# Fused attention block: batch 3's q and k projected earlier in the fill, batch 0's v later, image 2 read earlier, one semaphore per half image

## What was changed

q and k of batch 3 are projected behind unit 4 of phase -1 rather than unit 8. v of batch 0 is projected behind unit 1 of phase 0, after the first two exponential units. VectorE casts batch 3's second part behind unit 1 of phase 0 rather than at unit 8 of phase -1. The sync engine reads image 2 before the second shift load of batch 0. Each half of an image has its own semaphore, and TensorE waits for half 0 at unit 0 and for half 1 at unit 5 of the maxima. ScalarE's order and the ring follow.

```diff
--- before.py
+++ after.py
@@ -107,6 +107,7 @@
 
 ACT_BANKS, DVE_BANKS = 4, 3
 ACT_EXTRAS = {1: [("zq", -3)], 3: [("q", 4), ("k", 4)], 8: [("heads", -1), ("v", 1)]}
+ACT_FIRST = {-1: {3: [("q", 4), ("k", 4)]}, 0: {1: [("v", 0)], 3: [("q", 4), ("k", 4)], 8: [("v", 1)]}}
 DVE_EXTRAS = {1: [("out", -2)], 3: [("shift0", 1), ("ffn", -3)], 6: [("pv", -1)], 8: [("shift1", 1)]}
 
 
@@ -132,17 +133,17 @@
     return b + 1 + ahead, unit
 
 
-def ring_places(unit_of, extras):
+def ring_places(unit_of, extras, first={}):
 
     names = []
     for b in every_phase():
         for u in range(NU):
             names.append(unit_of(b, u))
-            names += [(what, b + ahead) for what, ahead in extras.get(u, ())]
+            names += [(what, b + ahead) for what, ahead in first.get(b, extras).get(u, ())]
     return {name: place for place, name in enumerate(n for n in names if real(n[1]))}
 
 
-ACT_AT = ring_places(lambda b, u: ("exp", b, u), ACT_EXTRAS)
+ACT_AT = ring_places(lambda b, u: ("exp", b, u), ACT_EXTRAS, ACT_FIRST)
 DVE_AT = ring_places(lambda b, u: ("max", *max_unit(b, u)), DVE_EXTRAS)
 
 
@@ -240,7 +241,7 @@
         x_loaded = [sem(f"x_loaded{i}") for i in range(RING)]
         xt_loaded = [sem(f"xt_loaded{i}") for i in range(XT_RING)]
         image_written = [sem(f"image_written{i}") for i in range(QK_RING)]
-        qk_loaded = [sem(f"qk_loaded{i}") for i in range(QK_RING)]
+        qk_loaded = [[sem(f"qk_loaded{s}_{i}") for i in range(QK_RING)] for s in range(2)]
         shift_loaded = [sem(f"shift_loaded{s}") for s in range(2)]
         stored = sem("stored")
         last_out = sem("last_out")
@@ -325,7 +326,8 @@
                 if b == 0:
                     wait_place(sp, act_emptied, ACT_AT, ("k", b))
                 if half == 0:
-                    wait_ring(sp, qk_loaded, b - QK_RING, 4, 4)
+                    for s in range(2):
+                        wait_ring(sp, qk_loaded[s], b - QK_RING, 2, 2)
                 first, second = RUNS[0][half], RUNS[1][half]
                 runs = qk_parts[b % 2][:, first:2 * second - first, :].rearrange("c (w r) q -> c w r q", w=2)
                 sp.dma_start(image[b % QK_RING].rearrange("w c r q -> c w r q")[:, :, 3 * half:3 * half + 3, :],
@@ -345,8 +347,8 @@
                     rows = slice(s * TILE_ROWS, s * TILE_ROWS + ROWS)
                     q = image[slot][0].rearrange("(s f i) r q -> s (i r) f q", s=2, i=HD)
                     k = image[slot][1].rearrange("(s f i) r q -> s (i r) f q", s=2, i=HD)
-                    sp.dma_start(q_move[slot][rows, :, :], q[s]).then_inc(qk_loaded[slot], 16)
-                    sp.dma_start(k_stat[slot][rows, :, :], k[s]).then_inc(qk_loaded[slot], 16)
+                    sp.dma_start(q_move[slot][rows, :, :], q[s]).then_inc(qk_loaded[s][slot], 16)
+                    sp.dma_start(k_stat[slot][rows, :, :], k[s]).then_inc(qk_loaded[s][slot], 16)
 
             def load_shift(b, s):
                 if not real(b):
@@ -372,10 +374,10 @@
                 write_image(b + 3, 1)
                 load_shift(b + 1, 0)
                 load_x(b)
+                read_image(b + 3)
+                load_xt(b + 6)
                 if b < 0:
                     load_shift(b + 1, 1)
-                read_image(b + 3)
-                load_xt(b + 6)
                 write_image(b + 4, 0)
                 if b >= 0:
                     load_shift(b + 1, 1)
@@ -634,21 +636,21 @@
                 for u in range(NU):
                     exponentials(b, u)
                     if u == 1:
+                        if b == 0:
+                            v_from_psum(0)
                         pv_from_psum(b - 1)
                         copy_maxima(b + 1, 0)
                         zq_from_psum(b - 3)
                     if u == 3 and b > -4:
                         qk_from_psum(b + 4, 0)
                         qk_from_psum(b + 4, 1)
-                    if u == 2 and b == -1:
-                        copy_maxima(0, 1)
                     if u == 5:
                         norm1(b - 2)
-                        if b != -1:
-                            copy_maxima(b + 1, 1)
+                        copy_maxima(b + 1, 1)
                     if u == 8:
                         heads_from_psum(b - 1)
-                        v_from_psum(b + 1)
+                        if b >= 0:
+                            v_from_psum(b + 1)
                     if u == 9:
                         round_z(b - 2)
 
@@ -862,6 +864,8 @@
                     if u == 0:
                         join_maxima(b + 1, 0)
                     if u == 1:
+                        if b == 0:
+                            second_part(3)
                         first_sum(b - 2, 0)
                         first_sum(b - 2, 1)
                     if u == 2:
@@ -893,8 +897,8 @@
                         second_stats(b - 3, 1)
                         if b < NBATCH:
                             scales(b - 2, 2)
-                        if -3 < b < 0:
-                            second_part(b + 4)
+                        if b == -2:
+                            second_part(2)
 
 
             def first_split():
@@ -971,7 +975,8 @@
                 if u == 0:
                     if b == 0:
                         pe.wait_ge(pool_setup, POOL_MASK)
-                    wait_ring(pe, qk_loaded, b, 4, 4)
+                if u == 0 or u == 5:
+                    wait_ring(pe, qk_loaded[u // 5], b, 2, 2)
                 return dve_ring(("max", b, u))
 
             def bank_for_exp(b, u):
@@ -1127,7 +1132,12 @@
                     project_qk(b + 4, 1)
                 for u in range(NU):
                     scores(b, u)
+                    if u == 4 and b == -1:
+                        project_qk(3, 0)
+                        project_qk(3, 1)
                     if u == 1:
+                        if b == 0:
+                            project_v(0)
                         project_out(b - 2)
                         pv(b - 1, 2)
                         turn_zq(b - 3)
@@ -1144,11 +1154,9 @@
                             warm_up(4)
                     if u == 8:
                         turn_maxima(b + 1, 1)
-                        if b == -1:
-                            project_qk(b + 4, 0)
-                            project_qk(b + 4, 1)
                         turn_heads(b - 1)
-                        project_v(b + 1)
+                        if b >= 0:
+                            project_v(b + 1)
                         pv(b, 1)
                         if b == NBATCH:
                             warm_up(2)
```

## The computation

```python
def _L0_attn_ref(encodings, attn_w, attn_b, out_w, out_b):
    qkv = encodings @ attn_w.T + attn_b
    qkv = qkv.reshape(b, n, HEADS, 3 * HEAD).transpose(0, 2, 1, 3)
    q, k, v = jnp.split(qkv, 3, axis=-1)
    mask = jnp.arange(n)[:, None] <= jnp.arange(n)[None, :]
    scores = jnp.einsum('bhki,bhqi->bhkq', k, q) / math.sqrt(HEAD)
    scores = jnp.where(mask, scores, NEG_INF)
    probs = jax.nn.softmax(scores, axis=2)
    combined = jnp.einsum('bhkq,bhkl->bhql', probs, v)
    ...
    return out @ out_w.T + out_b

def _L0_ffn_ref(lhs, rhs):          # row and column scales, round, clip to int8
    acc = jax.lax.dot_general(q_lhs, q_rhs, (((2,), (0,)), ((), ())), preferred_element_type=jnp.int32)
    return acc.astype(jnp.float32) * lhs_scale * rhs_scale

x = _layernorm(x + _L0_attn_ref(x, ...))
x = _layernorm(x + _L0_ffn_ref(x, rhs))
```

## The kernel as it stood

| | |
|---|---|
| median of 3 runs | 232.49 us (231.71 to 232.69) |
| profiled execution | 231.44 us, its span 229.6 us, mean granted clock 0.926 |
| busy share | PE 85%, DVE 80%, ACT 70%, POOL 60% |
| chain that ended last | PE 56%, DVE 20%, issue 7%, DMA 4% |
| DMA queues' issues | image 1 read from 19.13 us, image 2 from 30.91 us, image 3 from 40.05 us |
| shift DMAs of batch 0 | issued from 24.71 us |

### Its profile

One profiled execution on the slowest core, in us unless ns is written; L12 is line 12 of the kernel. 1 busy time (PEld: TensorE's weight loads), 2 busy tenths in 40 slices (PEclk: granted clock), 3 DMA queues, 4 the chain that ended last, 5 costly groups with the idle time before them and its releaser, 6 DMA issues.

```text
span 229.6 us, 10980 instructions
## 1 busy us (share of the span) xinstructions
PE 196.3 (85%) x4335; PEld 133.8 (58%) x4335; DVE 182.8 (80%) x554; ACT 161.2 (70%) x381; POOL 138.6 (60%) x276
## 2 busy tenths in 40 slices
PE   6369878989999999999999999999998989999710
PEld 3137555666666666666666666666665656666300
DVE  2928727887889999999999999999999999844744
ACT  3830045776888878787878787878786868798511
POOL 6725042633737686868686868686865343465463
PEclk9955577999999999999999999999999999999965
DMA  4497748949393849494949483949484610110101
GB/s 141 156 203 176 196 97 206 203 149 226 111 243 105 199 132 226 149 208 145 209 128 224 144 213 118 215 140 210 144 185 131 132 51 6 50 48 2 27 23 47
DMA packets 48259, 32.83 MB, mean 143 GB/s; under 512 B 4688, under 2 KB 48208, under 8 KB 48208
## 3 DMA queue, kind: packets, MB, share of 16 engines
q1 hardware_dynamic: 48064, 31.93, 56.1%
q10 hardware_dynamic: 144, 0.20, 0.3%
HBM read 17.17 MB, written 14.68 MB: 139 GB/s over the span
## 4 chain that ended last, share of the span: by engine, by line
PE 56%; DVE 20%; issue 7%; DMA 4%; ACT 2%; POOL 2%; SPq 1%; POOLq 0%; DVEq 0%; ACTq 0%
PE pv_bank L1023 18%; PE dve_bank L956 9%; DVE query_max L714 8%; PE dve_bank L1084 4%; PE dve_bank L1066 4%; PE act_bank L1052 4%; DVE ends_max L714 4%; DVE ffn L839 4%; PE dve_bank L966 3%; PE dve_bank L1033 3%; PE act_bank L1042 3%; PE act_bank L1075 2%; PE act_bank L1094 2%; PE act_bank L947 2%; DMA k_stat<-image 2%
## 5 line engine op out<-in xcount | busy, mean ns | idle before, releaser
L510 ACT ACTIVATE probs<-act_bank 128x512 f32<-128x512 f32 x160 | 88.2, 594 | 23.1 <-PE act_bank L966 22.8
L714 DVE TENSOR_REDUCE query_max<-dve_bank 128x2 f32<-128x512 f32 (+1 forms) x96 | 62.8, 680 | 9.5 <-PE dve_bank L966 9.2
L956 PE MATMUL dve_bank<-k_stat,q_move 48*64 48x256 bf16 (+3 forms) x1024 | 62.3, 243 | 5.3 <-DVE query_max L714 2.0
L947 PE MATMUL act_bank<-q_move,k_stat 50*64 50x256 bf16 (+3 forms) x1024 | 58.7, 234 | 0.3 <-issue 0.3
L956 PEld LDWEIGHTS dve_bank<-k_stat,q_move 48*64 48x64 bf16 x1024 | 40.7, 112 | 24.6 <-DVE ends_max L714 7.8
L714 DVE TENSOR_REDUCE ends_max<-dve_bank 128x8 f32<-128x512 f32 x64 | 43.0, 680 | 9.6 <-PE dve_bank L966 9.6
L1023 PE MATMUL pv_bank<-probs,v_stat 128*32 128x256 f32 (+3 forms) x1024 | 44.7, 304 | 0.5 <-ACT probs L510 0.4
L966 PE MATMUL dve_bank<-causal_t,identb 64*64 64x256 bf16 (+1 forms) x320 | 42.8, 261 | 0.0
L966 PE MATMUL act_bank<-causal,identb 64*64 64x256 bf16 (+1 forms) x320 | 40.8, 251 | 0.0
L947 PEld LDWEIGHTS act_bank<-q_move,k_stat 50*64 50x64 bf16 x1024 | 38.0, 107 | 1.5 <-issue 1.0
L457 POOL TENSOR_SCALAR rstd<-moments 128x2 f32<-128x2 f32 x32 | 6.1, 192 | 48.8 <-DVE moments L855 27.1
(11 more groups left out here) (98 smaller groups left out, 339.4 us busy)
## 6 DMA issues: line engine op xcount, KB each, us to landing
image<-qk_parts SPq DMA_DIRECT2D x32, 384.0 KB, 4.3
q_move<-image SPq DMA_DIRECT2D x32, 192.0 KB, 3.9
k_stat<-image SPq DMA_DIRECT2D x32, 192.0 KB, 4.4
xt_in<-xt_dram SPq DMA_DIRECT2D x16, 128.0 KB, 4.6
x_in<-x_dram SPq DMA_DIRECT2D x16, 128.0 KB, 2.3
out_dram<-o SPq DMA_DIRECT2D x15, 128.0 KB, 2.4
q_move<-shift SPq DMA_DIRECT2D x64, 4.0 KB
wqkv<-wqkv_dram ACTq DMA_DIRECT2D x1, 192.0 KB, 2.7
```

Source lines behind the costliest of these rows:

```text
L510: act.activation(probs[u][:, :], act_bank[at % ACT_BANKS][:, :], ACT.Exp, scale=SCALE).then_inc(act_emptied, 1)
L714: dve.tensor_reduce(top, keys, op=ALU.max, axis=AX.X).then_inc(dve_emptied, 1)
L947: pe.matmul(bank[64 * half:64 * half + 64, at:at + TOK - blk * KB], k_stat[slot][rows, head, blk * KB:(blk + 1) * KB], q_move[slot][rows, ...
L956: pe.matmul(bank[64 * half:64 * half + 64, at:at + keys], q_move[slot][rows, head, blk * KB:keys], k_stat[slot][rows, head, 0:keys], start ...
```

## Expected

The fill, up to about 40 us, was taken to set TensorE's lead, which lasts almost whole to the end. Waits of 2.4 us plus clock of 1.4 us make 3.8 us, giving 228.7 us, range 226.8 to 230.9.

## Measured

The kernel now needs 1.1% less time.

The changed kernel takes 229.31 us, the median of 13 runs (228.38 to 231.23), beside 232.0 us for the kernel before in as many. The ratio is 0.9887 (0.9865 to 0.9910): 1.1% or 2.6 us faster. The forecast was 228.7 us in a range of 226.8 to 230.9. The profiled execution took 228.38 us, the fastest of the 13, with a span of 226.6 us; against the span of before that is 3.0 us, a little more than the medians show.

A forecast was written before the change was run, and what follows sets the result against it.

The forecast's parts named there:

- The first wait: Batch 0's first scores waited 0.92 us for all of image 0; half 0 is enough: -0.9 us, within a joint -2.4.
- the second wait: Batch 1's scores waited 1.01 us for image 1; the projection fills this, batch 1 starting as before or 0.2 us later.
- VectorE's cast no longer blocks it: VectorE stood 4.15 us before batch 3's cast and TensorE 1.86 us behind it; claimed gone, within a joint -2.4 us.
- the half clock behind that stall is won back: TensorE ran 2.70 us at clock 0.50 behind the stall; about half of that and of the units before returns: -1.4 us.
- The lead that TensorE has when the fill ends: From 60 us TensorE is busy 47.48 of 50 us at full clock, so its lead should reach the end almost whole.
- Nothing waits for image 2's read: In the fill, the read moves up some 4 us into idle DMA and gives nothing.
- The way to the other side: Half clock through phase 0, image 2's read delays the second shift load: lead lost, 233.5 us; slower by over 0.5%: 0.03.

## Looking back

### Why the prediction was right in direction and 1.2 us too large

(b,u) stands for the exponentials of unit u of batch b, and lead for how much sooner they start than in the kernel before; a shift load brings the maxima of one half of a batch into `q_move`, and units 5 to 9 need that of half 1.

The forecast was 3.8 us less than 232.49; measured were 2.6 us less. The main cause of the measured outcome: TensorE goes from batch 0 to batch 1 in the fill without its wait for image 1, and the first exponential starts at 29.99 us instead of 32.70. How much of that lead stays is set by the row of transfers up to 47 us, which TensorE now catches up with. The change removes the wait for image 1 twice over, by the half-image semaphores and by the early projection. The half-image semaphores alone, in the kernel before, gave ratio 0.9883 and the first exponential at 30.87; the full change gave 0.9887; the full change without them, where batch 1 starts at once behind the projection, gave 0.9873. That this wait is the main cause rests on its being gone in every kernel that kept the gain, while each of the other cures is missing in at least one of them. The intervals of these ratios are 0.5 to 1.2 us wide to either side, so a part worth less than about 1 us cannot be told from the times.

- The first wait nearly goes, since half 0 of image 0 is enough, -0.9 us. Right in the fill: the first scores moved from 17.44 to 16.45 us. Not found in the sum: with one semaphore per image again they came at 17.53, and the time was 229.19 us, no slower. In the traces the two kernels are 1.1 us apart at (0,0), 0.1 us at (0,5) and 0.05 us at (1,5).
- The projection of q and k fills the second wait, the one for image 1. With the halves in the same change there was no second wait left to fill. Half 0 of image 1 landed at 23.09 us, before TensorE was done with batch 0 at 23.5; with the projection put back late, batch 1 simply started at 23.76 instead of 25.49, and the first exponential moved by 0.28 us. The 1.0 us in front of batch 1 belongs to the halves or to the projection, to either one, not to both.
- VectorE's cast no longer blocks it, TensorE's stall behind it goes, and the half clock behind that stall is won back. Right in the trace: the 4.15 us of VectorE and the 1.86 us of TensorE went and 36.1 to 38.8 us ran at full clock. The lead was 2.97 us at (0,2), where 2.4 had been forecast, and rose to 4.34 us at (0,4), by 1.37 us, where 1.4 had been forecast for the clock: up to there the terms of the sum hold, and together they are more than its 3.8. But it did not last. With both the projection and the cast put back the 4.15 us of VectorE were there again and the lead at (0,4) was 1.90 us, and yet the time was 229.27 us, ratio 0.9873, not told apart from the changed kernel.
- The lead that TensorE has when the fill ends, taken as 40 us, reaches the end almost whole. This is the step that missed, together with the next: a term for what the transfers take back was left out of the sum. The lead is kept from (2,0) on, to 0.02 us, but the fill's transfers still bind up to 47 us. The lead fell from 4.34 to 3.53 us at (0,5) and from 4.07 to 2.98 at (1,5), each time at a half 1 shift load that lay behind the images (the last landings at 35.53 and 45.82 us). These are 1.9 us; 0.5 came back between them.
- Nothing waits for image 2's read, so moving it up gives nothing. Wrong, and the dearest miss. The read moved up by 2.2 us (30.91 to 28.72), not by the 4 forecast, since image 2 was complete in DRAM only at 28.71. In the changed kernel the read itself was not waited for, but it stands at the head of a row: image 2's read, image 3's write, image 3's read, and only then the shift load of (1,5). With the sync engine's order put back alone the read began at 30.86 instead of 28.72 us, the load landed at 47.92 instead of 45.82, TensorE stood 3.4 us and then ran 5.7 us at half clock, and the time was 232.43 us beside 232.92: 0.9973 where the full change has 0.9887. The traces say why the order is needed here: the early projection holds batch 1's scores back to 25.49 us, so that batch 0's second shift is made at 29.47 us, behind image 2's landing in DRAM. With the halves alone, in the kernel before, it was issued at 27.41, ahead of that landing (28.46 there), and no shift load was waited for in the old order. That the early projection is what makes the order matter was not tried by a run of its own.
- The way to the other side that was named (image 2's read delays the second shift load, and the clock stays at half) was half there: the load was delayed and TensorE stood 0.83 us for it, but with the old order it stood 0.71 us at the same place for image 2 instead; the clock came up all the same, as the projection behind 33.35 us took 1.13 us instead of 2.08.

What stays open: with the two shift loads of half 1 issued from GpSimd's queue the exponential of (1,5) came 0.86 us sooner, and the time was no better, 229.48 us. TensorE stood 1.31 us up to 49.40 with no wait in the profile:

```profile
49.40 0.27 PE L972 MATMUL act_bank<-q_move,k_stat 50*64 50x192 bf16 x1 [1.31 <-issue]
```

Idle time of this sort stood also at 43.47 (0.79 us) with one semaphore per image and at 43.49 (0.46 us) with the late projection. The traces point at the loading of TensorE's instructions. Each trace holds 35 packets of 16 KB on an instruction queue, one per 257 of TensorE's instructions, and the last such packet before these three stops had landed 1.43, 1.67 and 1.76 us before TensorE went on. No run tried this. So it is shown that the transfers take the lead down, but not that 2.6 us is their limit. Nor was there a run with the wait for image 1 left in and the other cures kept, v later and the cast later, so what these give by themselves is not known. That the traces differ by up to 1.1 us in lead (3.03 changed, 1.89 with projection and cast late) while their times agree is also unexplained; each trace is one execution, and executions of the changed kernel differ by up to 2.9 us (228.38 to 231.23).

### What to carry to other kernels

When one change bundles several cures for the same wait, price them as alternatives and not as a sum: first ask which one alone removes the wait, then what the others still find to remove. And when an engine is moved ahead, follow the transfers to the next place where it meets them, with every transfer that stands ahead of them: a read for which nobody waits may stand in front of a 4 KB load on which everything waits.

### What the runs showed of the hardware that was not expected

- The granted clock of the profile's windows reads 1.00 from 12 to 31 us in the changed kernel, yet its matmuls take what they took at 0.50: 2.08 us for the four of the projection at 23.48, as in the kernel before, and 1.13 us for them behind 33.35. In this trace the first record of the clock stands at 33.2 us. Where a clock and the durations of the same matmuls disagree, go by the durations.
- A stand of TensorE of 3.4 us was followed by 5.7 us at granted clock 0.50, and the kernel before lost the clock from 35.4 to 38.9 us after its 1.86 us. Stands of 1.40 us (cast and projection late) and 1.47 us (halves alone) were followed by a fall to 0.50 for 3.4 us as well, from 34.5 and from 34.1 us on; stands of 0.83 and 1.20 us in the changed kernel and of 1.31 us with GpSimd's loads cost only themselves.
- A shift load of 4 KB issued at 42.79 us took 3.03 us to land behind the images; in the kernel before one issued at 30.20 us, with no image transfer ahead of it, took 1.74 us.
- In the eight traces TensorE makes eight stops of over 0.12 us after 14 us for which the profile names no wait. All of them ended 1.38 to 1.76 us after a 16 KB packet of an instruction queue had landed, while these packets come 5.4 to 5.5 us apart on average. That TensorE waited for instructions there is an inference from this and was not tested.
